# GNN on one core: VectorE's byte-to-bf16 casts of three products written as a maximum over an axis of length one

**Profiler page.** One profiled execution on the slowest core, in us unless ns is written; L12 is line 12 of the kernel. 1 busy time (PEld: TensorE's weight loads), 2 busy tenths in 40 slices (PEclk: granted clock), 3 DMA queues, 4 the chain that ended last, 5 costly groups with the idle time before them and its releaser, 6 DMA issues.

```text
span 13134.3 us, 135430 instructions
## 1 busy us (share of the span) xinstructions
PE 6140.8 (47%) x50938; PEld 5319.4 (41%) x50939; DVE 4313.0 (33%) x5302; ACT 3044.9 (23%) x2647; POOL 5168.7 (39%) x5056
## 2 busy tenths in 40 slices
PE   0011111117777776111599311299644443444999
PEld 0000000005565655000499200199633343333999
DVE  8800000006655555000255100055322222222555
ACT  0100000001244444000377200177400000000676
POOL 0167777770000000777300577600255555565000
PEclk8555555558999998555799655599866666666999
DMA  9941100118987666000366200166422222222565
GB/s 365 360 127 26 25 22 17 26 25 322 343 287 255 216 218 205 7 6 6 93 193 192 58 6 6 27 187 188 125 62 61 62 64 58 62 64 61 178 194 178
DMA packets 1352371, 1634.64 MB, mean 124 GB/s; under 512 B 288082, under 2 KB 1216339, under 8 KB 1351327
## 3 DMA queue, kind: packets, MB, share of 16 engines
q1 hardware_dynamic: 1041941, 1349.82, 32.6%
q10 hardware_dynamic: 148944, 219.91, 4.7%
q0 software_dynamic: 160896, 57.06, 3.0%
HBM read 1087.40 MB, written 538.71 MB: 124 GB/s over the span
## 4 chain that ended last, share of the span: by engine, by line
issue 44%; POOL 20%; PE 16%; another core or an unknown queue 14%; DVE 5%; ACT 1%; SPq 1%; DVEq 0%; DMA 0%; POOLq 0%; ACTq 0%
POOL cells L823 19%; PE pair L1329 14%; DVE u L355 2%; DVE u L356 1%; PE pair L1415 1%; SPq L997 0%; ACT u L1037 0%; DVE u L716 0%; POOL tab L830 0%; PE flip L1396 0%; PE flip L1446 0%; PE wide L1272 0%; DVE batch L750 0%; PE flip L1389 0%
## 5 line engine op out<-in xcount | busy, mean ns | idle before, releaser
L1329 PE MATMUL pair<-tab,u 128*128 128x193 bf16 (+1 forms) x41944 | 4046.9, 251 | 3789.5 <-issue 3722.5
L1329 PEld LDWEIGHTS pair<-tab,u 128*128 128x128 bf16 x41944 | 3642.8, 99 | 4206.7 <-issue 4087.4
L823 POOL DMA_INDIRECT cells<-val,idx x3328 | 3535.5, 1062 | 1647.9 <-issue 1064.0
L1102 ACT ACTIVATE u<-u 128x1536 bf16<-128x1536 uint8 x1617 | 2394.4, 1483 | 5822.1 <-remote 2654.9
L276 DVE CAST u<-u 128x1536 bf16<-128x1536 uint8 x1911 | 1825.2, 959 | 4091.8 <-remote 2500.0
L880 POOL DMA_INDIRECT u<-zrows,stage x1664 | 1585.6, 953 | 2088.2 <-DMA zrows<-batch 946.9
L1415 PE MATMUL pair<-u 128*128 x4880 | 1132.1, 398 | 1629.6 <-DVE u L716 1361.1
L1415 PEld LDWEIGHTS pair<-u 128*128 128x128 f32 x4880 | 1031.5, 239 | 1724.5 <-issue 1721.8
L830 POOL DMA_INDIRECT tab<-trow,sel x36 | 38.3, 1064 | 3301.9 <-DMA trow<-tab 3292.2
L1290 PE MATMUL wide<-u,wbd 128*128 128x512 f32 (+1 forms) x1120 | 586.6, 641 | 902.9 <-DVE u L580 403.5
L571 DVE TENSOR_TENSOR_SCAN u<-u,wide 128x768 f32<-128x768 bf16 x140 | 253.7, 1812 | 1506.5 <-remote 1301.8
(11 more groups left out here) (191 smaller groups left out, 2270.7 us busy)
## 6 DMA issues: line engine op xcount, KB each, us to landing
u<-cells SPq DMA_DIRECT2D x3528, 192.0 KB
cells<-zt SPq DMA_DIRECT2D x196, 1728.0 KB, 16.2
u<-in_ea SPq DMA_DIRECT2D x280, 384.0 KB, 3.7
ex_d<-u ACTq DMA_DIRECT2D x280, 384.0 KB, 4.6
u<-ex_d SPq DMA_DIRECT2D x208, 512.0 KB
pm_d<-u ACTq DMA_DIRECT2D x140, 384.0 KB
u<-pm_d SPq DMA_DIRECT2D x140, 384.0 KB, 4.5
cells<-val,idx POOLq DMA_INDIRECT x3328
```

The lines of the kernel that those rows point to most:

```text
L823: return pool.indirect_dma_start(out=cells[i], out_offset=bass.IndirectOffsetOnAxis(ap=col.bitcast(u32), axis=0), in_=of, in_offset=None)
L1102: return S.activation(to, of, ACT.Copy)
L1329: mm = M(bank[t % 2][:, 0:width], ring[:, q % nr, (j - c * CK) * P:(j - c * CK + 1) * P], table[:, j, 0:width], start=j == 0, stop=j == TJ ...
```

**Old kernel.**

- median of 3 runs: 13133.17 us (13114.84 to 13136.81)
- the profiled execution: 13136.11 us, span 13134.3 us, mean granted clock 0.721
- TensorE busy, matmul / weight load: 6140.8 us (47%) / 5319.4 us (41%)
- VectorE busy: 4313.0 us (33%)
- ScalarE busy: 3044.9 us (23%)
- GpSimd busy: 5168.7 us (39%)
- VectorE casts, line 276: 1911 of 959 ns, 1825.2 us
- ScalarE casts, line 1102: 1617 of 1483 ns, 2394.4 us

**Reference program.**

```python
h = relu(layernorm(x)); x = x + segment_sum((h * W0)[src], dst)
h = relu(layernorm(x)); x = x + sage(relu(sage(h)))     # mean over edges, twice
h = relu(layernorm(x)); x = x + edge_softmax_layer(h)   # softmax of edge features per dst
h = relu(layernorm(x))
x = x + segment_sum(h[j] @ W3.T + b3, i) / max(deg, 1)  # i = src, j = dst
# sage(x) = (segment_sum(x[src], dst) / max(deg, 1)) @ W_l.T + b + x @ W_r.T
```

**Modification.** In products 1, 2 and 4 VectorE's half of the casts is issued as a reduction: the source gets a further axis of length one, and the maximum over that axis is written. The values, the tiles and the waits are the same. Product 0 keeps the copy, and ScalarE's half is not touched. VectorE has 441 casts in each of the three products, 1323 in all.

```diff
@@ -522,6 +522,9 @@
+            def cast(to, of):
+                return V.tensor_reduce(to, of.unsqueeze(2), AX.X, ALU.max)
+
@@ -650,11 +653,11 @@
             def layer(p, tail, rest):
                 if p != 2:
-                    conv_first(dve, V.tensor_copy, 1, p)
+                    conv_first(dve, cast, 1, p)
                 for t in range(T):
                     m = t // B7 - 1
                     for c in range(NC):
-                        conv_at(dve, V.tensor_copy, 1, p, t, c)
+                        conv_at(dve, cast, 1, p, t, c)
                         if c == 1 and t:
```

**Outcome.** The kernel needs nearly the same time, 0.22% more.

Over 16 runs of each kernel the median goes from 13135.87 us (13114.84 to 13149.58) to 13163.41 us (13152.36 to 13176.39): the changed kernel takes 1.0022 times as long, with a 95% interval of 1.0014 to 1.0029, or 28 us more, 18 to 38 by the interval. The profiled execution took 13154.13 us, with a span of 13152.3 us at a mean granted clock of 0.719.

What follows compares the result with a forecast made beforehand. TensorE was taken to set the pace, busy 149.38 of 150 us in product 1 and 144.74 in product 2. Terms of 11, 4 and 3 us gave +18 us, 13151 us; the forecast was 13153 us, 13125 to 13270.

Steps and rivals of the forecast that it cites:

- The price of one reduction: VectorE's cast of 1536 elements as a reduction: 1.045 ns an element, about 1.75 us, 0.8 us more than the copy.
- The feared two cycles an element: VectorE's reduction with an output for every input: 3.3 us a cast, VectorE paces all three products, about 2000 us more, 15100 us.
- VectorE has the time: Products 1 and 2: VectorE goes from 83.4 to about 140 busy of 150 us; casts still fit into TensorE's 2.14 us.
- The milder way to a slower end: Products 1 and 2: small gaps eat VectorE's last 7% and it falls behind, 13250 us.
- The wait in product 1: After each seventh tile, the cast before the tile's sum delays the batch work TensorE awaits: 14 x 0.8, 11 us.
- product 2, 4 us forecast: Product 2's batch work also ends later, but a part is hidden behind ScalarE's root: 4 us.
- The first casts of the products: The first casts of the products, now slower as reductions, add 3 us to the end.

**Why the prediction was right in its forecast and where a term was off.**

The forecast was 13153 us, 2 above a sum of 18 us more than before (11 in product 1, 4 in product 2, 3 for first casts), with 0.50 for a time within 0.2% and 0.46 for a slower one. The time came out 28 us above that of before, 0.22%, inside the range of 13125 to 13270 and just across the line. The path was the forecast one, but the largest part of the loss, the clock in product 2, was not in the sum. That the time is inside the range all the same is in part luck: its upper end left room for another reason, VectorE falling behind, which did not come.

**The main cause.** After every seventh tile VectorE does a batch of node work that TensorE waits for. It begins with the sum of the tile that completes the batch, and in VectorE's queue one cast stands directly before that sum (that of the next tile's second position, or first, in every other batch). As a reduction it takes 1750 ns instead of 960, so the sum, and all the batch work behind it, comes up to 0.8 us later; and in product 2, where TensorE's wait is now 2.72 or 3.34 us long, its granted clock falls to half at each of the 13 waits that were looked at, where it fell at 3 before. About 17 of the 21.6 us that 12 batches of product 2 lose are this clock, and about 5 are the wait. With only these 26 of the 1323 casts as reductions the kernel was 1.0026 times as long as before (1.0015 to 1.0038); with the other 1297 alone it was 0.9997 (0.9987 to 1.0007).

**The price of one reduction: right.** It was read off two other reductions at 1.045 ns an element, 1.75 us, and measured 1750 ns. The feared two cycles an element, for a reduction that writes as much as it reads, are not there. The Trainium skill says in "VectorE: DVE Perf Modes", section "The perf-mode tier table (the rule you actually need)", that `tensor_reduce` has only the 1x mode while `tensor_copy` has faster ones. The trace agrees, 1750 ns to 960 for the same 1536 elements, though the table's columns are for bf16 and fp32 and the source here is bytes.

**VectorE has the time: right.** The prediction had it busy 140 of 150 us in product 1, and it was 136.98. The milder way to a slower end, that small gaps eat the rest and VectorE falls behind, did not come: with 136.00 of 150 us busy and only the 26 casts before a batch's sum put back as copies, TensorE did 1744 matmuls in 150 us, as before. In product 4 TensorE did 7486 matmuls of the product in 660 us, 7487 before, and a batch takes 66.05 us in both. VectorE's extra 1013 us of work was free but for those casts.

**The wait in product 1: right, with one batch too many.** 14 times 0.8 us, 11 us, was forecast. TensorE's turns behind two waits in a row, first before and then after:

```profile
6631.59 0.98 PE L1366 MATMUL flip<-ident,u 128*128 128x128 f32 x7 [0.62 <-DVE u L640]
6698.16 0.93 PE L1366 MATMUL flip<-ident,u 128*128 128x128 f32 x7
...
6642.26 0.98 PE L1369 MATMUL flip<-ident,u 128*128 128x128 f32 x7 [1.42 <-DVE u L643]
6709.49 0.98 PE L1369 MATMUL flip<-ident,u 128*128 128x128 f32 x7 [0.50 <-DVE u L643]
```

The wait goes from 0.62 to 1.42 us in one kind of batch and from 0 to 0.50 in the other; two batches took 133.9 us before (6639.55 to 6773.42) and 135.4 after (6650.21 to 6785.59). That is 0.75 us a batch, and 9.8 us for 13: the fourteenth batch is done after the loop, with no cast before it, and its wait is 2.70 us in both kernels. The whole stretch grew by 12 us, 931.10 to 943.12.

**The term that was mis-sized: product 2, 4 us forecast, 21.6 measured over 12 batches.** The step held that the slower cast adds less than 0.8 us a batch there, a part hidden behind ScalarE's square root. That is right for the wait: 0.8 us more in every other batch (2.54 to 3.34), nothing in the rest (2.72 both times), 6 x 0.8 = 4.8 us in 12 batches. What it left out, with no word on it, is the clock. From the start of the seven turns to the next long run of matmuls the same work took 4.65 us before (8858.30 to 8862.95) and 6.24 after (8887.05 to 8893.29) in one kind of batch, and 6.09 in the other (8956.81 to 8962.90). A fall of the clock thus cost about 1.5 us (1.3 to 1.6, and once 2.7, at the second wait after). It came at 3 of the first 13 waits before and at all 13 after; among the 12 batches that are 2 falls, 2.7 us together, and 12 falls, 19.4 us together, 16.7 us more. With TensorE kept at work in the wait by 24 matmuls whose result nobody reads, the clock stayed up and the 12 batches took 821.6 us instead of 841.1, and the whole kernel's ratio went from 1.0022 to 1.0008; the same filling on the kernel before gave 1.0001. Between the two filled kernels product 2 differs by 4.7 us, the 4.8 of the wait alone. So about 17 of the 21.6 us are clock, by both ways of counting.

The Trainium skill, in "TensorE: Matmul & The Clock Gate", section "Part 1: The HAM clock gate (the "warmup" mystery)", has the clock at one of two levels, 1.2 and 2.4 GHz, by how busy the engine has been; the rows here agree, 1.00 before the wait and 0.50 behind it.

**The first casts of the products, 3 us: not seen.** No stretch shows them apart. With all casts but the 26 as reductions, the first ones too, the stretch of product 1 was 2.2 us longer than before (933.27 us, before 931.10), but two kernels whose product 1 is the same differ by 1.2 there (931.10 and 929.95), and the time was that of before.

**What stays open.** The two stretches together are about 34 us longer in the profile, and the runs say 28, 18 to 38 by the interval. In the profiled execution the rest, from the end of product 2 to the last matmuls, happened to be shorter by 22.6 us (3726.5 to 3703.9, between the starts of the last long pieces of products 2 and 4 in the chain). It varies among all six traces from 3703.7 to 3726.5 with no order by what was changed, and the shortest is that of the kernel before with the extra matmuls in the waits of product 2, whose edge layer is the same code. The batches of product 4 have no part in it: from the second one to the last long piece they take 792.64 us before and after. So this is taken as scatter of the edge layer and not as an effect; it was not tested by itself. It is open, too, why the clock falls at a wait of 2.72 us each time in the changed kernel and at 3 of 7 in the kernel before, with the same wait.

**What to carry to other kernels.**

An engine that is busy 91% of the time can be free, and 26 of its 1323 instructions can cost everything: ask which instruction stands in the queue directly before the one that another engine waits for, and make that one fast, or move it behind, which was not tried here. Where TensorE already idles for some microseconds at regular places, look at the duration of the matmuls just behind the wait as well as at the wait: here 4.8 us more of waiting cost 21.6 us in all. A cast from byte to bf16 should stay a copy: the reduction over an axis of length one does the same and takes 1.8 times as long here.

**What the runs showed of the hardware that had not been expected.**

The fall of the clock isn't decided by the length of the wait alone. Of the seven waits of 2.72 us in the kernel before, four were followed by matmuls at full rate (turns of 0.95 us, 24 matmuls of 2.17), and three, the first, seventh and thirteenth wait of product 2, by a slow stretch; in the kernel after all seven were (1.70 and about 2.9 us, at the first 0.96 and 3.75). With the other 1297 casts as reductions and the 26 as copies it was the same three as before. With only the 26 casts changed, the second and third wait of product 2 (3.34 and 2.72 us) cost no clock, and every one from the fourth did. Adding 2.14 us of matmuls whose result nobody reads ended it at all 13 waits, in both kernels.
